# VectorE's program for the edge stage of a graph network, written out without its loop over tiles

### What does this kernel compute?

```python
def _sage(x, src, dst, W_l, b_l, W_r):
    msg_sum = jax.ops.segment_sum(x[src], dst, num_segments=N_NODES)
    cnt = jax.ops.segment_sum(jnp.ones((src.shape[0],), x.dtype), dst, num_segments=N_NODES)
    aggr = msg_sum / jnp.maximum(cnt, 1.0)[:, None]
    return aggr @ W_l.T + b_l + x @ W_r.T
src, dst = (edge_index[0], edge_index[1])
h_fwd = _sage(x, src, dst, W_l_f, b_l_f, W_r_f)
h_bwd = _sage(x, dst, src, W_l_b, b_l_b, W_r_b)
```

### Which lines change?

`windows` can be given another reader. VectorE passes `fetch`, which only loads the packed word; `parts`, which takes it apart, is called after the two head keys have been issued. The other engines keep `load`, which does both at once. VectorE's number of pairs that are written out goes from 0 to all of them (T // 2 = 10), so that its loop over pairs is gone; the inner loop over groups stays.

```diff
-                def load(eng, w):
-
-                    packed = eng.value_load(par[0:1, ds(w, 1)])
+                def fetch(eng, w):
+
+                    return eng.value_load(par[0:1, ds(w, 1)])
+
+                def parts(eng, packed):
+
                     before = eng.compute_val((packed >> SHIFT) & (2 ** 15 - 1))
                     offset = eng.compute_val(packed & (2 ** SHIFT - 1))
                     return nc.s_assert_within(before, 0, most, skip_runtime_bounds_check_because="it counts groups"), offset
 
+                def load(eng, w):
+
+                    return parts(eng, fetch(eng, w))
+
-                def windows(eng, work, start):
+                def windows(eng, work, start, read=load):
 
                     def pair(i):
                         ranges = load(eng, i * (2 * XW))
                         for n in range(2 * XW):
-                            ranges = work(i, n // XW, n % XW, ranges, lambda n=n: load(eng, i * (2 * XW) + (n + 1)))
+                            ranges = work(i, n // XW, n % XW, ranges, lambda n=n: read(eng, i * (2 * XW) + (n + 1)))
...
-                            following = load_next()
+                            packed = load_next()
                             for q in range(FQ):
                                 dve.tensor_scalar(fok[:, q, :], ioh[:, :], key[:, ds(chunk(before, offset, q - FQ), 1)], None, ALU.is_equal).then_inc(s_fkey[q], 1)
+                            following = parts(dve, packed)
                             with dve.Fori(before, following[0]) as n:
                                 group(n)
                             return following
 
-                        windows(dve, window, 0)
+                        windows(dve, window, T // 2, fetch)
```

### What does the profiler show before the change?

How to read it: one execution, slowest core, us unless ns; L and a number is a source line. 1 busy time by engine, 2 the same in 40 slices (tenths; PEclk the granted TensorE clock), 3 DMA queues, 4 the chain that set the end, 5 groups by cost and what they waited for, 6 DMA issues and landing times. The chain is left out here.

```text
span 1906.5 us, 32085 instructions
## 1 busy us (share of the span) xinstructions
PE 1690.6 (89%) x9425; PEld 1105.7 (58%) x9426; DVE 987.5 (52%) x2789; ACT 674.1 (35%) x1356; POOL 248.6 (13%) x310
## 2 busy tenths in 40 slices
PE   6888888997989999998899999999939966996998
PEld 5334455666757323334658999998624444644657
DVE  7899988887568663345302000000366744235862
ACT  3113445673034575663223444443213303101220
POOL 2000000001010006600450000000700020400002
PEclk8999999998999999998799999999969976998989
DMA  2001112226650000001243112211310002241001
GB/s 81 0 14 56 56 56 82 111 111 198 187 155 1 1 1 1 1 1 57 93 151 103 64 62 96 74 63 63 99 55 0 0 9 75 70 152 37 1 1 57
DMA packets 86130, 118.92 MB, mean 62 GB/s; under 512 B 6276, under 2 KB 72254, under 8 KB 85920
## 3 DMA queue, kind: packets, MB, share of 16 engines
q1 hardware_dynamic: 80736, 106.79, 16.5%
q0 software_dynamic: 3936, 10.37, 1.7%
q10 hardware_dynamic: 1376, 0.66, 0.1%
HBM read 70.92 MB, written 46.87 MB: 62 GB/s over the span
## 5 line engine op out<-in xcount | busy, mean ns | idle before, releaser
L727 PE MATMUL bank<-onehot_key,onehot_low 128*128 128x320 bf16 x1304 | 221.7, 302 | 29.2 <-DVE onehot_low L542 21.5
L538 DVE TENSOR_SCALAR onehot_key<-iota_keys,edge_keys 128x640 bf16<-128x640 f16 x652 | 231.0, 382 | 9.9 <-PE bank L727 9.2
L1817 ACT ACTIVATE hidden<-bank,b_cols 128x128 f32<-128x128 f32 x344 | 126.4, 368 | 177.3 <-PE bank L1754 153.8
L727 PEld LDWEIGHTS bank<-onehot_key,onehot_low 128*128 128x128 bf16 x1304 | 102.9, 98 | 135.9 <-DVE onehot_key L538 73.1
L1891 DVE TENSOR_TENSOR slot_columns<-bank,b_rows 128x256 f32 x43 | 18.3, 425 | 289.4 <-PE bank L1760 289.4
L1754 PEld LDWEIGHTS bank<-slot_columns,w 128*128 128x128 f32 x1376 | 161.9, 194 | 5.7 <-issue 3.5
L1754 PE MATMUL bank<-slot_columns,w 128*128 x1376 | 162.3, 277 | 3.3 <-issue 3.3
L1760 PE MATMUL bank<-w,hidden 128*128 128x256 f32 x688 | 155.6, 380 | 0.0
L605 ACT ACTIVATE edge_low_shifted<-edge_low,window_offset 128x631 f16<-128x631 f32 x81 | 66.6, 824 | 208.2 <-DVE onehot_low L542 202.4
L1760 PEld LDWEIGHTS bank<-w,hidden 128*128 128x128 f32 x688 | 127.7, 191 | 15.3
L542 DVE TENSOR_TENSOR onehot_low<-iota_low,edge_low_shifted 128x256 bf16<-128x256 f16 x326 | 109.5, 336 | 0.2
(11 more groups left out here) (473 smaller groups left out, 2798.1 us busy)
## 6 DMA issues: line engine op xcount, KB each, us to landing
AT_dram<-at_strip SPq DMA_DIRECT2D x20, 640.0 KB, 3.8
A_dram<-a_strips SPq DMA_DIRECT2D x20, 640.0 KB, 2.9
sg_strip<-AT_dram SPq DMA_DIRECT2D x20, 640.0 KB, 3.9
back_strip<-A_dram SPq DMA_DIRECT2D x24, 480.0 KB, 6.4
w<-in_L_ffn_W1p SPq DMA_DIRECT2D x8, 1024.0 KB, 5.2
w<-in_L_ffn_W2p SPq DMA_DIRECT2D x8, 1024.0 KB, 7.8
slot_rows<-ty_zero SPq DMA_DIRECT2D x1, 6144.0 KB, 24.0
slot_columns<-slot_rows SPq DMA_DIRECT2D x12, 512.0 KB, 9.4
```

What stands on the lines that cost most here:

```text
L538: dve.tensor_scalar(ohk[:, q, :], ioh[:, :], key[:, ds(chunk(n, offset, q), 1)], None, ALU.is_equal).then_inc(s_key[q], 1)
L727: last = pe.matmul(bank[2 * (x % 2) + h][:, 0:HB], ohl[q // 2][:, :, q % 2], ohk[:, q, h * HB:(h + 1) * HB], start=False, stop=q == Q - 1, ...
L1817: act.activation(hid[:, f, 0:P], bank[f % 4][:, 0:P], ACT.Gelu, bias=b1[:, ds((e + 1) * FB + f, 1)]).then_inc(s_rg, 1)
```

### How fast was the old version?

| what | value |
|---|---|
| median of 3 runs | 1906.71 us (1906.23 to 1913.11) |
| the profiled execution's own time | 1908.23 us |
| its span | 1906.5 us |
| PE busy over the span | 1690.6 us (89%) |
| DVE busy over the span | 987.5 us (52%) |
| line 538, one-hot keys, DVE | 231.0 us busy, 652 instructions, 382 ns each |
| line 727, product of a group, PE | 221.7 us busy, 1304 instructions, 302 ns each |
| line 542, one-hot lows, DVE | 109.5 us busy, 326 instructions, 336 ns each |

### What happened to the run time?

Run time stayed within half a per cent, down by 0.49%.

| | before | after |
|---|---|---|
| median of 20 runs of each | 1908.92 us (1905.69 to 1916.62) | 1900.19 us (1888.94 to 1906.44) |
| ratio | | 0.9951, 95% interval 0.9942 to 0.996 |
| span of the profiled execution | 1906.5 us | 1903.3 us |
| mean granted clock of TensorE in it | 0.949 | 0.945 |

The change takes 0.49% off, or 9.4 us by the ratio, against a forecast of 11 us. The interval of the ratio excludes 1.

A forecast was written before the change was run, and what follows sets the result against it. VectorE was taken to set the edge stage's pace; 12 to 15 us off its idle time, less 1 to 4 us lost to TensorE, gave 1906.7 - 11, or 1895.7 us, forecast as 1896 us, range 1886 to 1908 us.

The forecast's parts named there:

- all 21.5 us of that idle time: Larger-gain case: all VectorE idle time ahead of the head's keys and lows in the edge stage goes, giving 1886 us.
- VectorE sets the pace: Edge stage: TensorE idles 21.5 and 13.6 us, VectorE waits only 9.2 us, so most idle time removed comes off the end.
- the loop's way back and the arithmetic on its index go: VectorE's loop over pairs: if only five loop-start gaps and a little arithmetic go, 4 to 5 us, about 1902 us.
- two keys of 0.68 us cover the unpacking: Window's head on VectorE: unpacking moved behind two keys that run for 0.68 us, which should cover it.
- 6 to 9 us of the issue gap stay: Ahead of the head's keys and lows: the load stays where it was, so 6 to 9 of 21.5 us remain.
- part of the gain is lost to TensorE's blocking: Edge stage: TensorE is later more often, its 9.2 us of blocking grows, and 1 to 4 us are lost.
- The rival, stalls for fetched code in each window: VectorE's longer straight code stalls about 0.3 us in each of 80 windows, 24 us more, 1920 us; slower chance 0.11.

### Why the prediction came out right

The forecast was 11 us less, from a sum of two parts: 12 to 15 us taken from VectorE's idle time ahead of each window's head, and 1 to 4 us of that lost to TensorE. (The kernel's time less all 21.5 us of that idle time is 1885.2 us and not 1886 us, which changes nothing.)

The main cause of the measured 9.4 us (ratio 0.9951) is that VectorE sets the pace of the edge stage and that at most of its 80 windows, and at its nine changes of pair, the engine is held up by its own sequencer, which has the register loads, register arithmetic and branches to do; the change took work from that sequencer. The stage went from 391.4 to 380.2 us.

**That VectorE sets the pace** was right. After the change TensorE still waited 18.5 us for VectorE's one-hot lows. With VectorE's register loads and unpacking removed altogether, the ranges being constants, the stage took 364.5 us and the program 1.6% less than before (ratio 0.9841): even 27 us less in the stage still came off the end.

**That the loop's way back and the arithmetic on its index go** was right, and was sized too small. The prediction gave 4 to 5 us to the gaps at the loop's start and a little arithmetic. With VectorE's program written out and nothing else changed, the stage was 6.7 us shorter: 9 changes of pair by 0.42 us each (3.8 us) and, in each window, 0.057 us ahead of the head's keys (4.6 us), less 1.7 us elsewhere. The list of waits had shown only gaps ahead of the lows for this; it did not show the 4.6 us.

**That two keys of 0.68 us cover the unpacking** was wrong, and this is the step that failed. With the word taken apart behind the keys and the loop kept, the time from the lows to the first key fell by 0.160 us, but that from the second key to the first group rose by 0.128 us. The keys start 0.30 us apart, and the sequencer reached what stood behind the second one too late for the first key of both to count. Three added register operations there raised that interval from 0.452 to 0.658 us where the sequencer was late already, which is their full time from start to start (0.069 us each), and by 0.169 us on average over the 70 windows that had them. Moving the load of the word between the keys left the sum of the three intervals at 1106 against 1115 ns, and moving one operation behind the groups took 38 ns off one interval and put 29 ns on another. So where the sequencer is late, the place of its work around a change of window hardly matters, and its amount does. The part still gave 5.0 us alone (80 times 0.032 us, and 2.4 us inside and between the groups), and with the 6.7 us it makes 11.7 us, near the 11.2 us measured for both.

**That 6 to 9 us of the issue gap stay, because the load stays,** was about right for the gap ahead of the head's keys (8.6 us) and too low in all: 12.5 us of listed issue gaps are left of 21.9 us. With constants in place of the load and the unpacking, none was listed. A load took 0.31 us with idle DMA engines and 0.85 us on average when a strip was being stored. A second load in 70 of the windows cost 0.27 us each.

**That part of the gain is lost to TensorE's blocking** did not happen in this change: VectorE's wait for its buffers stayed at 9.1 us. So two errors offset each other in the sum of 11 us: less came off VectorE than expected from covering (5.0 us alone, where 12 to 15 us less the 4 to 5 us of the loop leaves 7 to 11 us), more from the loop, and nothing was lost to TensorE. That 11 us came so near to the 11.2 us of the stage is in part luck.

**The rival, stalls for fetched code in each window,** exists but is small. The written-out program fetched 16 more packets of instructions. Four gaps of 0.44 to 0.48 us between the head's keys and a group, at 201.9, 269.7, 372.2 and 412.9 us, are not in the kernel before, and each is followed within 0.5 us by a packet of 8192 bytes of code (202.1, 270.2, 372.6, 413.3 us). They make 1.8 us, not the 24 us of the rival; the other packets came without such a gap. These gaps belong to the written-out code. In two further executions of the changed kernel they stand in the same four windows (0.82 to 0.86 us from the second key to the group, where windows with a late sequencer otherwise have 0.45 us). With the program written out alone three of these windows show the same 0.31 us too much (0.61 us instead of 0.30 us), and with the loop kept none does. Where carrying the range over made the code shorter, they moved to other windows, at 226.2, 313.6 and 358.2 us. That they come from crossing into the next block of code fits all of this; no run changed the place of the code alone. The Trainium skill (Runtime: NRT & Kernel Launch, Instruction fetch mechanics) says that a taken branch to code outside the resident window has to wait for the fetch and that kernels therefore prefer unrolling where they can. The runs here show the gain of unrolling, 0.42 to 0.46 us at each change of pair; that a taken branch is what waits at the four gaps no run shows.

**From the stage to the end.** 11.2 us left the stage, and 9.4 us the time of the runs, but only 3.2 us the two profiled spans. The difference arises behind the stage. These are windows of 100 us, before and then after, where the columns are the busy time of PE, PE's weight load, DVE, ACT and POOL with the number of instructions, then the granted clock, the share of the DMA engines and GB/s:

```profile
700.00:800.00 100.00, 97.18 (x538) 32.21 (x536) 37.78 (x45) 62.01 (x119) 60.56 (x25) 1.00 0.00 1
1800.00:1900.00 100.00, 92.00 (x384) 67.59 (x383) 52.19 (x102) 15.63 (x29) 18.60 (x33) 0.93 0.07 24
```

```profile
700.00:800.00 100.00, 97.19 (x506) 32.71 (x503) 32.53 (x38) 59.58 (x114) 60.56 (x25) 0.97 0.00 1
1800.00:1900.00 100.00, 92.00 (x378) 68.79 (x375) 48.04 (x94) 13.68 (x25) 17.93 (x31) 0.90 0.08 26
```

TensorE's granted clock was lower in the profiled execution after, in stages that the change doesn't touch. (The counts of products can't be compared directly, since the kernel after has got 7 to 9 us further in the same window.) Followed product by product, the kernel after is 10.8 us ahead at 547 us, 9.4 us at 725 us and only 6.5 us at 743 us. In that stretch its granted clock was 0.86 (715 to 740 us of its span), against 1.00 in the same work before. Over the 20 runs of the changed kernel the time follows the mean granted clock: 1888.94 us at 0.955 and 1906.44 us at 0.944, about 1.5 us for each 0.001 (correlation -0.98). The one profiled run was among the slower.

That explains the profiled spans, but not quite the runs. The 11.2 us of the stage lie just outside the interval of the first comparison (7.6 to 11.1 us) and outside that of the changed kernel run again (ratio 0.9962, 4.2 to 10.3 us). The mean granted clocks of 33 runs after and 60 runs before, 0.9474 and 0.9479, don't differ beyond their noise. At equal granted clock a straight-line fit through these runs puts the change at 8.6 us. So about 2 us of the stage's gain don't reach the end, and where they go stays open.

### What carries over to other kernels?

Count what an engine's sequencer has to do at each change of a small work item (register loads, register arithmetic, branches), and compare it with the time from instruction to instruction, not with the time of several instructions ahead: moving such work behind the next two instructions hid a fifth of it here. Removing it paid in full for an index operation of 0.053 us in each window; removing a load and an unpacking, some 0.5 us of the sequencer's time in each window (0.31 us and three operations 0.07 us apart), took 0.24 us out of the head's intervals and 12.8 us (0.16 us a window) off the stage, since the rest had been covered by compares already or came back as waits for TensorE. A list of idle times leaves short gaps out; intervals from start to start show whether a gap was closed or only spread. When a change is worth half a per cent, measure its stage in the trace as well, since here the stage repeated to 0.1 us while whole runs of one kernel differed by 17.5 us.

### What did the runs show of the hardware?

- A register load of one word from SBUF took VectorE's sequencer 0.31 us (at most 0.32 us) with idle DMA engines, and up to 0.92 us while 640 KB strips were being stored, on VectorE, TensorE (0.92 us) and ScalarE (0.89 us) alike. The Trainium skill (DMA: Bandwidth & Descriptors, Latency and other measured facts) gives a floor of about 0.6 us for `tensor_load`, the name that this load's rows have in the trace; with idle DMA engines this case's loads are below it, and the measurement decides.
- A row of a register operation on VectorE's sequencer lasts 0.040 to 0.045 us, but such operations started 0.069 to 0.074 us apart (0.074 us in the unpacking), and three of them delayed the next compare by 0.206 us where the sequencer was late.
- A loop's way back on VectorE cost 0.42 to 0.46 us more than going straight on, with a load and an unpacking in both cases.
- A load or register operation whose value nobody uses is dropped from the built program, even in single windows (90 loads instead of 170, 210 operations instead of 240): only the counts in the trace told this.
- In written-out code VectorE stood 0.31 to 0.41 us longer than usual at three or four windows of 80, in the same windows in each execution of one kernel and in others when the code got shorter.
